# Tokens numbered four to a partition, and the last gates in ScalarE's scale

## What was changed

Token t of a batch lies on partition t // 4, in tile t % 4. Loads of x and y and the stores then move, for each partition and batch, one run of 2 KB instead of four of 512 B; the token numbers that go with the rows are made to match. In `final` all gates are ScalarE's scale, and DVE's multiplications for units 1, 3 and 5 are gone.

```diff
-        GATED = (1, 3, 5)
         def unit_rows(t, u):
-            return src.rearrange("o (k p) d -> p (o k) d", p=P)
+            return src.rearrange("o (p k) d -> p o (k d)", p=P)
+
+        def runs(t, u):
+            return unit(t, u).rearrange("p (o k) d -> p o (k d)", k=K)
...
-            sp_.dma_start(unit(x_sb, 0), unit_rows(x_d, 0)).then_inc(s_x[0], 16)
+            sp_.dma_start(runs(x_sb, 0), unit_rows(x_d, 0)).then_inc(s_x[0], 16)
...
             for u in range(1, NU):
-                sp_.dma_start(unit(x_sb, u), unit_rows(x_d, u)).then_inc(s_x[u], 16)
+                sp_.dma_start(runs(x_sb, u), unit_rows(x_d, u)).then_inc(s_x[u], 16)
...
             def load_y(l, u, slot, loaded):
-                sp_.dma_start(slot, src.rearrange("(k p) d -> p k d", p=P)).then_inc(loaded, 16)
+                sp_.dma_start(slot.rearrange("p (o k) d -> p o (k d)", k=K),
+                              src.rearrange("(o p k) d -> p o (k d)", p=P, k=K)).then_inc(loaded, 16)
...
             def store(h):
-                sp_.dma_start(out_d[h].rearrange("(k p) d -> p k d", p=P),
-                              unit(x_sb, u)[:, K * i:K * i + K]).then_inc(s_out[i], 16)
+                sp_.dma_start(out_d[h].rearrange("(p k) d -> p (k d)", p=P),
+                              unit(x_sb, u)[:, K * i:K * i + K].rearrange("p k d -> p (k d)")).then_inc(s_out[i], 16)
...
-            g.iota(token[:].bitcast(I32), [[P, NT]], base=0, channel_multiplier=1).then_inc(s_const, 1)
+            g.iota(token[:].bitcast(I32), [[TB, NB], [1, K]], base=0, channel_multiplier=K).then_inc(s_const, 1)
...
             def final():                                   # ScalarE
                 for u in range(NU):
                     y = y_all[u]
-                    if u in GATED:
-                        act.wait_ge(FIN["gated"], GATED.index(u) + 1)
-                    else:
-                        act.wait_ge(*y_in(1, u))
+                    act.wait_ge(*y_in(1, u))
                     for h in range(2):
-                        if u in GATED:
-                            a.activation(y[:, part], y[:, part], ACT.Silu).then_inc(FIN["silu"], 1)
-                            continue
                         for k in range(part.start, part.stop):
                             last = a.activation(y[:, k, :], y[:, k, :], ACT.Silu, scale=gates[:, k:k + 1])
...
                 for u in range(NU):                        # VectorE
                     times_att(u)
-                    if u + 1 in GATED:
-                        dve.wait_ge(*y_in(1, u + 1))
-                        y = y_all[u + 1]
-                        v.tensor_tensor(y, y, unit(gate, u + 1).unsqueeze(2).to_broadcast([P, KU, D]),
-                                        ALU.mult).then_inc(FIN["gated"], 1)
                     plus_x(u)
```

More of the change, by code:

```diff
@@ L205, in build @@
         Y_IN = [sem(f"y_in{n}") for n in range(len(LOADS))]
-        FIN = {n: sem(f"fin_{n}") for n in ["gated", "silu", "times_att", "added"]}
+        FIN = {n: sem(f"fin_{n}") for n in ["silu", "times_att", "added"]}
         def xnt(l, b):
```

## The computation

```python
xn = _layernorm(x, axis=-1)
s = _L0_attn_ref(xn, ...)
g = _silu(_L0_ffn_ref(xn, ...))          # expert output times TOP_K = 2
x = x + s * g
xn = _layernorm(x, axis=-1)
s = _L1_attn_ref(xn, L1_attn_W_qkv)
g = _silu(_L1_ffn_ref(xn, ...))          # expert output times gate
x = x + s * g
```

## The kernel as it stood

| | before |
|---|---|
| time, median of 3 runs | 710.76 us (709.6 to 712.06) |
| profiled execution | 710.74 us, span 709.0 us |
| PE / DVE / ACT / POOL busy | 501.9 / 530.3 / 512.3 / 330.0 us |
| loads of x, 8 of 512 KB | 6.9 us from issue to landing (median) |
| loads of y, 16 of 512 KB | 7.2 us |
| stores of the output, 16 of 256 KB | 3.5 us |
| DMA packets | 134525, 69.13 MB; under 2 KB 126368 |
| highest rate in one of 40 slices of the span | 338 GB/s |

### Its profile

How to read it: one execution, slowest core, us unless ns; L and a number is a source line. 1 busy time by engine, 2 the same in 40 slices (tenths; PEclk the granted TensorE clock), 3 DMA queues, 4 the chain that set the end, 5 groups by cost and what they waited for, 6 DMA issues and landing times.

```text
span 709.0 us, 18405 instructions
## 1 busy us (share of the span) xinstructions
PE 501.9 (71%) x5427; PEld 410.1 (58%) x5428; DVE 530.3 (75%) x1216; ACT 512.3 (72%) x1145; POOL 330.0 (47%) x338
## 2 busy tenths in 40 slices
PE   1247889999997999999102373777676899999800
PEld 0135566777785888898001351555455788889700
DVE  3866979999984777677359768788987677767648
ACT  3995677888895767777268864789987776767535
POOL 2600000777771767677300411777740376867710
PEclk9998999999998999999655555799999999999955
DMA  8998000233313344333560460223223143433189
GB/s 223 338 275 189 1 1 1 61 106 113 114 49 62 80 86 85 85 77 70 130 167 1 45 76 19 83 82 93 92 64 61 35 77 87 80 84 85 48 208 265
DMA packets 134525, 69.13 MB, mean 97 GB/s; under 512 B 79194, under 2 KB 126368, under 8 KB 134464
## 3 DMA queue, kind: packets, MB, share of 16 engines
q1 hardware_dynamic: 114624, 47.28, 27.3%
q0 software_dynamic: 19840, 21.07, 12.6%
HBM read 30.93 MB, written 33.18 MB: 90 GB/s over the span
## 4 chain that ended last, share of the span: by engine, by line
PE 32%; DVE 25%; ACT 13%; issue 11%; POOL 11%; DMA 4%; SPq 2%; DVEq 1%; POOLq 0%; ACTq 0%
PE bank L1152 11%; PE bank L1151 10%; POOL sorted_rows L409 10%; PE bank L1153 9%; ACT tv L464 3%; ACT slots L473 3%; DVE ss L997 2%; DMA w<-experts_y 2%; DVE stats L730 2%; POOL experts_y L420 1%; ACT pt L620 1%; SPq L332 1%; DVE w L1118 1%; DVE x_sb L1125 1%; DVE pt L976 1%
## 5 line engine op out<-in xcount | busy, mean ns | idle before, releaser
L420 POOL DMA_INDIRECT experts_y<-prob,ids x156 | 171.1, 1097 | 111.5 <-DVE prob L1088 66.7
L409 POOL DMA_INDIRECT sorted_rows<-xn,pos x128 | 132.9, 1038 | 160.8 <-DVE pos L916 122.4
L620 ACT ACTIVATE pt<-bank,b 128x256 f32<-128x256 f32 x312 | 122.8, 475 | 60.8 <-PE bank L1153 41.5
L1151 PE MATMUL bank<-w,h 128*128 x624 | 121.8, 219 | 4.4 <-DVE h L1082 3.1
L1152 PE MATMUL bank<-w,h 128*128 x624 | 119.1, 219 | 0.1
L1153 PE MATMUL bank<-w,h 128*128 x624 | 119.0, 219 | 0.0
L1151 PE MATMUL bank<-xgt,w 128*128 128x256 f16 x312 | 85.7, 275 | 7.6 <-DMA ids<-sorted_rows 3.8
L1153 PE MATMUL bank<-xgt,w 128*128 128x256 f16 x312 | 85.8, 275 | 0.0
L1152 PE MATMUL bank<-xgt,w 128*128 128x256 f16 x312 | 85.8, 275 | 0.0
L1078 DVE CAST h<-pt 128x512 f16<-128x512 f32 x78 | 36.0, 461 | 51.9 <-ACT pt L620 51.9
L1151 PEld LDWEIGHTS bank<-w,h 128*128 128x128 f16 x624 | 60.7, 97 | 14.5 <-issue 11.4
(11 more groups left out here) (197 smaller groups left out, 1453.2 us busy)
## 6 DMA issues: line engine op xcount, KB each, us to landing
sorted_rows<-slots SPq DMA_DIRECT2D x2, 5031.0 KB, 31.9
w<-experts_y SPq DMA_DIRECT2D x16, 512.0 KB, 7.2
x_sb<-in_L_attn_x SPq DMA_DIRECT2D x8, 512.0 KB, 6.9
h<-in_L_ffn_w SPq DMA_DIRECT2D x16, 256.0 KB
h<-in_L_ffn_W SPq DMA_DIRECT2D x16, 256.0 KB, 3.0
out<-x_sb SPq DMA_DIRECT2D x16, 256.0 KB, 3.5
experts_y<-prob,ids POOLq DMA_INDIRECT x156
w<-in_L_ffn_w POOLq DMA_DIRECT2D x16, 128.0 KB, 24.3
```

What stands on the lines that cost most here:

```text
L409: g.indirect_dma_start(rows_d[l][:, :], bass.IndirectOffsetOnAxis(pos[:, t:t + 1], 0), xn16[:, t, :], None).then_inc(L[l][f"scat{t % 4}"], 16)
L420: g.indirect_dma_start(y_d[l][:, :], bass.IndirectOffsetOnAxis(ids[:, r, t:t + 1], 0), y_sb[:, s % 4, t, :], None, bounds_check=NT * P - 1 ...
L620: a.activation(h32[:, g, c * TS:c * TS + TS], bank[:, 2 + 2 * (r % 2) + g, c * TS:c * TS + TS], ACT.Gelu if l == 0 else ACT.Relu, bias=b1[ ...
L1151: pe.matmul(out, left(0), right(0), start=start, stop=False)
```

## Measured

Change in run time: -1.3%.

The changed kernel takes 699.28 us (median of 4 runs, 697.68 to 703.23) against 710.74 us (median of 4 runs): ratio 0.9866, 95% interval 0.9836 to 0.9897. This recorded ratio is not the quotient of the two medians, which is 0.984: the medians differ by 11.5 us, while the ratio puts the gain at 9.5 us (7.3 to 11.7 us). The profiled execution took 700.35 us with a span of 698.6 us, 10.4 us less than before. A second job, with other runs of both, gave 698.12 us against 708.99 us, 10.9 us between the medians, ratio 0.9869 (0.9834 to 0.9903), which is 9.3 us (6.9 to 11.8 us).

The account below looks back on a forecast made before the run. Three short stretches change; the long ones between, bound by TensorE and GpSimd's scatters, keep their instructions. Gains of 1.0 + 3.5 + 0.8 + 2.5 + 0.6 = 8.4 us gave 702.5 us, between 698.0 and 707.0.

Parts of the forecast that it names:

- the front: Start of the kernel: the chain waits 4.19 us for the second x unit; fewer packets give about 1 us less.
- the first y load of the last stage: Start of the last stage: the first y load, 4.15 us, gives back 0.8 us.
- the tail: Last stage: DVE loses three gate multiplications, then ScalarE paces at 2.45 us per unit; end 702.7 instead of 705.3, 2.5 us less.
- The middle: Eight y loads gating the layer: about 1.4 us per unit instead of 1.81, plus an earlier first landing, 3.5 us together.
- Last store: End of the kernel: the last store, with a median of 3.5 us, gives back perhaps 0.6 us.
- The slower way: Longer runs no faster, 64 added activations not overlapping take 24.7 us: tail 2 us later, 713 us; chance of slower 0.03.

Follow-up runs that it names:

- the second trace: The changed kernel itself, unedited, profiled a second time against the kernel before: 698.12 us, ratio 0.9869.

## Looking back

### Why the prediction was right, and which step failed

Right in direction and range: 702.5 us was forecast, between 698 and 707, and 699.28 us measured. The forecast's sum of 8.4 us lies near the 7.8 us that the changed stretches gave in the first trace partly by luck: 1.0 us too much for the front and 0.4 us too much for the first y load of the last stage nearly cancel 0.9 us too little for the tail. The rest of the gain was not forecast. Main cause: the middle's y loads, which gate the second layer, follow each other at 1.40 us per 512 KB unit with 2 KB runs instead of 1.84 us (3.5 us with the first landing), and VectorE's tail is three gate products shorter (3.4 us). With the long runs alone, and VectorE's gate products kept, the kernel was by ratio 4.9 us faster (0.9931); with the gates moved to ScalarE alone, and 512 B runs kept, 1.9 us (0.9973).

- **The middle, forecast 3.5 us: right.** ScalarE makes all eight SiLUs before it normalises, so the last load gates the layer. From first issue to the SiLU of the last load 17.11 us became 13.65 us; with only these loads put back to 512 B runs it was 17.09 us. The seven units behind the first took 9.77 us instead of 12.91, 1.40 us each as forecast (from 1.84; the forecast had read 1.81 from the first gap): 284 and 376 GB/s for 512 KB. They gave 3.1 us instead of 2.8, and the first landing 0.3 us (4.20 to 3.88 us) instead of 0.7. Over all seven traces a unit took 1.82 to 1.84 us with 512 B runs and 1.40 to 1.47 us with 2 KB runs. The Trainium skill, "DMA: Bandwidth & Descriptors", Specifications, gives 512 B as the least transfer that reaches line rate. This case's trace differs: 512 B runs moved at 284 to 288 GB/s where 2 KB runs reached 356 to 376.
- **The tail, forecast 2.5 us with ScalarE setting the pace: mis-sized, 3.40 us.** This is the step that failed, in two places. The forecast let ScalarE take 2.45 us per unit for eight units and ended the new tail at 702.7 us, 21.4 us behind its first SiLU; 21.23 us were measured, so its length was nearly right. But it compared this end with 705.3 us, where in the kernel before only the first of the last two additions ends. The second ends at 705.87 us: 0.6 of the missing 0.9 us lies there, and another 0.1 us in rounding (705.3 less 702.7 is 2.6). The pace was wrong too, though it cost only 0.2 us. 2.45 us contains the full length of the last activation, and those in a row follow each other closer. Measured: 64 activations in 18.80 us, 0.294 us each and 2.35 us per unit, under VectorE's 2.41 us per unit (four instructions of 0.60 us). VectorE kept the pace, and the tail lost all of its three products of 1.14 us: 24.63 to 21.23 us. The Trainium skill, "ScalarE: Activation LUTs", What ACT_TABLE_LOAD costs, says that activations back to back overlap by about 93 ns. The trace agrees: they are 385 ns long each and 294 ns apart.
- **The two changes to the tail are not independent.** With the gates alone the tail was 22.07 us, because ScalarE then waited 1.09 us for the last three y units. With the long runs alone it was 24.63 us, as before. Only both give 21.23 us. The forecast saw the loads only at the tail's beginning.
- **First y load of the last stage, forecast 0.8 us: 0.4 us** (4.18 to 3.80 us; 0.1 us in the second trace). **Last store, forecast 0.6 us: 0.55 us** (3.13 to 2.58 us from last addition to end).
- **The front, forecast 1.0 us: hardly there.** The second x unit landed after 3.73 instead of 4.19 us, and the normalisation began 0.57 us earlier. At the first scatter of sorted rows nothing was left of it in one trace (124.91 and 124.87 us) and 0.6 us in the other (124.27 us). Over all traces that point lies between 124.9 and 126.0 us with 512 B loads of x (three traces) and between 123.9 and 125.1 us with 2 KB loads (four). The means differ by 0.7 us, but the ranges overlap: a gain of the front is not shown.
- **The slower way, activations at their full 0.386 us each:** did not happen; they are 0.294 us apart.
- **What stays open.** The stretches with changed instructions gain 7.8 us in one trace and 7.2 us in the other; the ratios put the gain at 9.5 us (7.3 to 11.7) and 9.3 us (6.9 to 11.8). Both intervals hold what the stretches give, so the difference may be chance. In the first trace it lies between the first scatter of sorted rows and the middle's first y load, 220.26 to 217.73 us, where no instruction changed. There the second expert tile of the first layer got its rows late before the change (its first matmul 3.72 us behind the first tile's) and early after it (1.84 us). TensorE's granted clock, 0.50 there before and 1.00 after, is not enough as a cause: in the changed kernel's second trace it fell too, to a mean of 0.57 for 4 us, and the stretch was 217.87 us. All three traces with every transfer in 2 KB runs have the early tile, all four with some still, or again, in 512 B runs the late one, 3.70 to 3.84 us behind. So this part may belong to the change after all, by a way that no run shows.

### What to carry to other kernels

When a whole stage waits for its last load, take the time from the first issue to the last landing, not the median from issue to landing: the latter hardly moved (7.2 to 7.0 us) while the loads got 3.5 us faster. Where two engines alternate, compare the pace of a long row of instructions, not the length of a short one, before you say which will set the pace. When you forecast a stretch, take its old and its new end at the same event: here the old end was read one addition early, which cost the forecast 0.6 us. And when a consumer gets faster, look at what feeds it: here the gates were worth 2.6 us with short runs and 3.4 us with long ones.

### What the runs showed of the hardware

2 KB runs to 128 partitions moved at 356 to 376 GB/s in four traces, 512 B runs at 284 to 288 GB/s in three (seven loads of 512 KB in 9.77 us after the change and 12.91 us before; 12.88 us with only these loads put back to 512 B). With either length the 16 DMA engines were full (share 1.04 and 1.20). TensorE's clock fell to 1.2 GHz in different places in two executions of one kernel: the same eight f32 matmuls took 2.24 us in one and 1.25 us in the other, and the stretch around them, from the middle's last y load to the last stage's first, 314.74 and 311.06 us. So in this kernel a difference of 3 us between two single traces, in a stretch that the edit does not touch, is no evidence.
